# Mixture-of-experts stage: Gelu and the product with the routing weights as one operation of 1024 columns per step instead of two of 512

## The chip, the cores and the metric

The program runs on one core of a Trainium2 chip. The metric is the device time of one launch in microseconds (us). Before the change it is 5696.67 us, the median of three runs that lie between 5692.97 and 5696.88 us.

## The reference

The program computes a whole network on 128 samples of 128 tokens with 64 features. A tokeniser of convolutions comes first, then a layer with L1-distance attention and a routed feed-forward net, then a layer with causal attention and a mixture of experts. Only the last part matters here. Each token is a row of 64 numbers:

```python
logits = tokens @ router_w.T
probs = softmax(logits)
rw, re = top_k(probs, 2)
rw = rw / max(rw.sum(-1), 1e-12)
combine = zeros((N, 8)).at[arange(N)[:, None], re].set(rw)
out = tokens
for e in range(8):
    h = gelu(tokens @ w1[e] + b1[e])
    out = out + combine[:, e:e + 1] * (h @ w2[e] + b2[e])
```

There are 16384 tokens, normalised first, and the result is added to the input. The kernel computes every expert on every token and multiplies by `combine`, which is zero for six of the eight experts.

## The kernel before, in words

`experts` holds the last stage. All activations (`h`) are in SBUF. The stage walks over 8 turns of 16 samples. A turn has 8 steps `k`: two halves of 8 samples, and in each half four pairs of experts (`ep = k % 4`). Two experts of 64 hidden units fill the 128 partitions. A step covers 1024 columns in two blocks `b` of 512. Samples lie in pairs, one on partitions 0 to 63 and one on 64 to 127, so block 0 uses the upper rows of the array and block 1 the lower rows.

The work of a step t and its engines:

- **H**, TensorE, L2030: hidden layer, two products (one for each block) into PSUM banks 0 and 1. It waits until ScalarE has read these banks in the step before (semaphore `hid`).
- **C**, TensorE, L2038: the routing weights, spread over the partitions of each expert by a product with a selection matrix, into banks 2 and 3. It waits until VectorE has read them in the step before (`scaled`).
- **Gelu**, ScalarE, L1975: banks 0 and 1 to `hid`, one operation for each block.
- **S**, VectorE, L1944: `scaled_hid` = `hid` times banks 2 and 3, one operation for each block. It waits for Gelu of its block and for C of its block.
- **O**, TensorE, L2007 (`second`): second layer of the step before, two products into halves of bank 4 (`start` at the first pair, `stop` at the last). It waits for S of its block.

`hid` and `scaled_hid` have two buffers, by `k % 2`. The four PSUM banks of H and C have one each. Each engine runs its instructions in the order written in `step`; engines meet at semaphores alone. On TensorE the order of a step is H(t), C(t), O(t-1), then extras: at k = 1 and 5 the sum of the half (L2050, L2052), at k = 1 the transposed weights (L2056), at k = 0 and 1 transposed tokens of the next turn (L2064), at k = 2 the router's logits of the next turn (L2072), and at k = 0 the routing weights turned (L2020) ahead of H.

Between its products S, VectorE prepares the next turn: from the logits it computes softmax and the two best experts (`front`, k = 2 to 6), and the layer norm of the turn after (`norm`, k = 1, 2, 7). ScalarE computes one exponential per turn at k = 2 (L1994), which needs its table loaded, and Gelu's table is loaded again at k = 3. The first two turns and the last two are written out; the others run in a loop of two turns, where semaphore values come from registers.

In the prediction H(3) means H in step k = 3 of a turn, and so on. The functions that the change touches:

Of the kernel before, what the change touches and what calls it, by code (L numbers as in the profile page):

```python
# [9 lines left out]
ALU = mybir.AluOpType  # L10
ACT = mybir.ActivationFunctionType
# [62 lines left out]
def count(value):  # L74

    return max(value, 0) if isinstance(value, int) else value
# [1674 lines left out]
EP = EXPERTS // 2  # L1751
# [20 lines left out]
def experts(nc, A, h, PS, given):  # L1772
# [8 lines left out]
    with ExitStack() as ctx:  # L1781
        p = Part(nc, ctx, "ex")
        p.mine.append(given.loaded)
        rw, w1, w2, b1, b2, ident, earlier, select_f32 = (
            given.rw, given.w1, given.w2, given.b1, given.b2, given.ident, given.earlier, given.select_f32)
# [15 lines left out]
        hid = p.sb("hid", [P, 2, 2, HALF // 2 * TOK])  # L1801
        scaled_hid = p.sb("scaled_hid", [P, 2, 2, HALF // 2 * TOK])
        oT = p.sb("oT", [P, HALF // 2, TOK])
        s = p.sems(LN_SEMS + "warm x_psum xT x_kept logit_psum max shifted exp total total_inv norm above "
                   "equal tie beaten rank sel sel_sum guarded sel_inv weight high after_high middle parts zeroed converted "
                   "partsT_psum partsT wT_psum wT hid_psum hid c_psum scaled "
                   "oT_psum oT o_psum res out")
        out_v = A.out.rearrange("n t d -> t n d")

        def run(eng, step):  # L1810

            def turn(n, slot):
                for k in range(2 * EP):
                    step(n, slot, k)
            for n in range(-2, 2):
                turn(n, n % 2)
            with eng.Fori(1, TURNS_E // 2 - 1) as i:
                turn(2 * i, 0)
                turn(2 * i + 1, 1)
            for n in range(TURNS_E - 2, TURNS_E + 1):  # L1820
                turn(n, n % 2)

        def there(n):

            return not isinstance(n, int) or 0 <= n < TURNS_E

        def half_ends(n, k):

            return there(n) if k >= EP else there(n - 1)

        with nc.Block() as block:
            @block.sync
            def _(sp):
                with sp.Fori(0, 2 * TURNS_E) as m:
                    sp.wait_ge(s.res, m + 1)
                    sp.dma_start(out_v[:, bass.ds(m * HALF, HALF), :], h[:, bass.ds(m * HALF, HALF), :])\
                        .then_inc(s.out, 16)
                sp.wait_ge(s.out, 16 * 2 * TURNS_E)
# [13 lines left out]
            def _(dve):  # L1852
# [84 lines left out]
                def step(n, slot, k):  # L1937
                    t = 2 * EP * n + k
                    if there(n):
                        for b in range(2):  # L1940
                            dve.wait_ge(s.hid, 2 * t + b + 1)
                            dve.wait_ge(s.c_psum, 2 * t + b + 1)
                            dve.wait_ge(s.oT_psum, count(t - 1))
                            nc.vector.tensor_tensor(scaled_hid[:, k % 2, b], hid[:, k % 2, b], PS[:, 2 + b, :], ALU.mult)\  # L1944
                                .then_inc(s.scaled, 1)
                    if half_ends(n, k) and k % EP == 1:
                        m = 2 * n + k // EP - 1
                        dve.wait_ge(s.o_psum, m + 1)
                        dve.wait_ge(s.x_kept, n + k // EP)
                        hm = h[:, bass.ds(m * HALF, HALF), :]  # L1950
                        nc.vector.tensor_tensor(hm, hm, PS[:, 5, :].rearrange("p (n d) -> p n d", d=D), ALU.add)\  # L1951
                            .then_inc(s.res, 1)
                    if there(n + 1):
                        front(n + 1, 1 - slot, k)
                    if there(n + 2):
                        norm(n + 2, k)

                run(dve, step)

            @block.scalar  # L1960
            def _(act):
                act.wait_ge(given.loaded, 16 * len(given.loads))
                nc.scalar.activation(warm[:], b1[:, 0:1], ACT.Gelu).then_inc(s.warm, 1)

                def step(n, slot, k):
                    t = 2 * EP * n + k
                    if there(n) and k == 0:
                        act.wait_ge(s.partsT_psum, n + 1)
                        act.wait_ge(s.c_psum, count(16 * (n - 1)))
                        nc.scalar.activation(partsT[:, slot, :], PS[:, 7, :], ACT.Copy).then_inc(s.partsT, 1)  # L1970
                    if there(n):
                        for b in range(2):
                            act.wait_ge(s.hid_psum, 2 * t + b + 1)
                            act.wait_ge(s.scaled, count(2 * t + b - 3))
                            nc.scalar.activation(hid[:, k % 2, b], PS[:, b, :], ACT.Gelu, bias=b1[:, k % EP:k % EP + 1])\  # L1975
                                .then_inc(s.hid, 1)
                    if half_ends(n, k) and k % EP == 0:
                        m = 2 * n + k // EP - 1
                        act.wait_ge(s.oT_psum, t)
                        act.wait_ge(s.o_psum, m)  # L1980
                        nc.scalar.activation(oT[:].rearrange("p a t -> p (a t)"), PS[:, 4, :], ACT.Copy).then_inc(s.oT, 1)
                    if there(n + 1) and k in (0, 1):
                        f, c = n + 1, k
                        act.wait_ge(s.x_psum, 2 * f + c + 1)
                        act.wait_ge(s.hid_psum, count(16 * (f - 1)))
                        nc.scalar.activation(xT[:, 1 - slot, 4 * c:4 * c + 4, :].rearrange("p a t -> p (a t)"), PS[:, 6, :],
                                             ACT.Copy).then_inc(s.xT, 1)
                    if there(n) and k == 1:
                        act.wait_ge(s.wT_psum, n + 1)
                        act.wait_ge(s.o_psum, 2 * n)  # L1990
                        nc.scalar.activation(wT[:], PS[:, 7, 0:TOK], ACT.Copy).then_inc(s.wT, 1)
                    if there(n + 1) and k == 2:
                        act.wait_ge(s.shifted, n + 2)
                        nc.scalar.activation(prob[:], prob[:], ACT.Exp).then_inc(s.exp, 1)  # L1994

                run(act, step)

            @block.tensor
# [226 lines left out]
```

## Time and profile before

| | |
|---|---|
| median of three runs | 5696.67 us |
| profiled execution, its own time | 5701.0 us |
| its span, first to last instruction | 5699.3 us |
| TensorE, VectorE, ScalarE busy over the span | 95%, 90%, 89% |
| mean granted TensorE clock | 0.988 |

Most of the time goes to the L1-distance attention, the stages ahead of 5400 us. The experts' steps with Gelu run from about 5443 us to 5692.7 us. The busy shares above are those of the whole span and say little on this stage, so the rows below are of its stretch alone. A row of the timeline gives the start, the length, the engine, the line, and in square brackets how long the engine stood idle ahead of it and what ended that; "x4" in a row of TensorE is two products of two passes each. In the rows that group instructions, the first number behind the bar is busy time, the second the mean length of one.

### The profile page before, as it was taken

The page shows a single profiled execution, that of the slowest core. Times are in us where ns is not written, and L with a number is a line of the kernel's source. Part 1 is how long each engine was busy: PE and PEld are TensorE (multiplying, and loading weights), DVE is VectorE, ACT ScalarE, POOL GpSimd, SP SyncE. Part 2 cuts the span into 40 slices and gives each one's busy share as a digit, 9 for nine tenths or more (in the row PEclk, how much of TensorE's full clock was granted, in tenths as well). Part 3 has the DMA queues.
Part 4 walks back from the last instruction along what each step waited for, and adds up shares of the span by engine and source line. Part 5 has one row for each costly group of instructions (what it writes and reads, how often), then busy time and mean ns, then how long its engine had stood idle before and what let it go on. Part 6 is the DMA issues. An engine that isn't in the chain of part 4 may idle for free. (4 is left out here: it accounts for less than half of the span.)

```text
span 5699.3 us, 133696 instructions
## 1 busy us (share of the span) xinstructions
PE 5389.4 (95%) x50198; PEld 2215.0 (39%) x50198; DVE 5139.8 (90%) x8868; ACT 5061.5 (89%) x7262; POOL 414.4 (7%) x301
## 2 busy tenths in 40 slices
PE   7889999999999999999999999999999879989878
PEld 3433333333333333333333333333333556666533
DVE  5889999999999999999999999999999758888676
ACT  3589999999999999999999999999999649999844
POOL 1100000000000000000000000000000223333320
PEclk9999999999999999999999999999999979999989
DMA  8822222222222222222222222222222200000000
GB/s 150 148 56 69 69 69 66 77 68 69 69 67 76 68 69 69 70 77 65 67 69 72 75 66 68 67 78 69 69 66 68 68 1 1 0 0 0 1 12 19
DMA packets 402341, 342.67 MB, mean 60 GB/s; under 512 B 64722, under 2 KB 373970, under 8 KB 383954
## 3 DMA queue, kind: packets, MB, share of 16 engines
q1 hardware_dynamic: 401090, 332.80, 23.2%
q8 instruction: 410, 6.72, 0.5%
q10 hardware_dynamic: 656, 1.63, 0.2%
q14 instruction: 185, 1.52, 0.1%
HBM read 181.14 MB, written 153.11 MB: 59 GB/s over the span
## 5 line engine op out<-in xcount | busy, mean ns | idle before, releaser
L1324 ACT ACTIVATE arena<-l_qs,l1w_nxh 128x1024 f32<-128x1024 f32 x3712 | 3901.5, 1144 | 94.8 <-PE banks L1344 91.4
L1344 PE MATMUL banks<-arena,l1w_window 128*32 128x512 f32 x32768 | 3600.1, 594 | 59.8 <-DVE arena L1276 29.7
L1276 DVE TENSOR_SCALAR arena<-l_qs,l1w_xT 128x1024 f32<-128x1024 f32 x4480 | 3085.1, 745 | 83.4 <-PE banks L1344 83.1
L1344 PEld LDWEIGHTS banks<-arena,l1w_window 128*32 128x32 f32 x32768 | 1023.3, 110 | 2491.5 <-issue 2178.7
L1615 ACT ACTIVATE ca_pr<-ca_sc,ca_nmax 128x128 f32<-128x128 f32 x1024 | 396.9, 400 | 14.4 <-DVE ca_nmax L1586 14.4
L120 POOL TENSOR_TENSOR rt_ln_rstd<-rt_ln_var,rt_ln_minus_half 128x8 f32<-128x8 f32 x16 | 26.5, 1654 | 4215.9 <-DVE rt_ln_var L110 4215.9
L1537 POOL TENSOR_TENSOR ca_pr<-ca_pr,ca_tot 128x1024 f32<-128x1024 f32 x128 | 242.9, 1898 | 473.8 <-DVE ca_tot L1564 473.8
L1578 DVE TENSOR_TENSOR ca_sc<-banks,arena 128x1024 f32<-128x1024 f32 x128 | 156.7, 1224 | 107.5 <-PE banks L1672 107.5
L1184 DVE SCALAR_TENSOR_TENSOR banks<-banks,l_xterm,l_terms 128x128 f32<-128x128 f32 x768 | 222.8, 352 | 0.0
L1202 DVE TENSOR_TENSOR l1w_a<-l1w_a,l_den 128x512 f32<-128x512 f32 x256 | 175.6, 686 | 44.6 <-issue 44.6
L1615 ACT ACTIVATION_READ_ACCUMULATOR ca_pr<-ca_sc,ca_nmax 128x1 f32 x1024 | 204.2, 199 | 0.0
L1208 DVE STREAM_TRANSPOSE l_aT<-l1w_a 128x512 f32<-128x512 f32 x256 | 180.5, 705 | 0.1
L1191 DVE TENSOR_REDUCE l_den<-l1w_a 128x4 f32<-128x516 f32 x256 | 174.9, 683 | 3.9 <-ACT l1w_a L1299 3.9
L1627 ACT ACTIVATE ca_prT<-banks 128x1024 f32<-128x1024 f32 x128 | 130.9, 1022 | 39.5 <-PE banks L1740 37.7
L1299 ACT ACTIVATE l1w_a<-banks 128x512 f32<-128x512 f32 x256 | 150.0, 586 | 17.9 <-DVE banks L1184 17.9
L1586 DVE TENSOR_REDUCE ca_nmax<-ca_sc 128x8 f32<-128x1024 f32 x128 | 155.1, 1212 | 1.2
L1672 PE MATMUL banks<-ca_k,ca_q 64*128 64x128 f32 x2048 | 151.7, 289 | 0.9 <-issue 0.9
L1175 DVE TENSOR_TENSOR l_v<-banks,l1w_bv 128x1024 f32<-128x1024 f32 x128 | 152.2, 1189 | 0.0
L1688 PE MATMUL banks<-ca_xT,arena 64*128 64x256 f32 x1024 | 138.1, 390 | 6.9 <-DVE ca_k L1582 3.5
L1722 PE MATMUL banks<-ca_prT,ca_v 128*64 128x128 f32 x2048 | 138.5, 277 | 4.7 <-ACT ca_outT L1633 4.6
L1740 PE MATMUL banks<-arena,ca_pr 128*128 128x128 f32 x1024 | 141.6, 281 | 0.0
L1733 PE MATMUL banks<-arena,ca_xT 64*128 64x512 f32 x256 | 73.9, 654 | 71.6 <-ACT ca_k L1642 36.8
(269 smaller groups left out, 4426.7 us busy)
## 6 DMA issues: line engine op xcount, KB each, us to landing
l_bounce<-l1w_a SPq DMA_DIRECT2D x1024, 64.0 KB, 2.1
l_eT<-l_bounce SPq DMA_DIRECT2D x256, 256.0 KB, 3.2
l_by_query<-l_aT SPq DMA_DIRECT2D x1024, 64.0 KB, 2.5
l_aS<-l_by_query SPq DMA_DIRECT2D x64, 1024.0 KB, 4.9
arena<-tok_bounce SPq DMA_DIRECT2D x96, 128.0 KB, 7.5
l1w_xT<-l_x SPq DMA_DIRECT2D x128, 64.0 KB, 4.0
arena<-in_x_rows_dram SPq DMA_DIRECT2D x56, 128.0 KB, 5.0
tok_bounce<-tok_h SPq DMA_DIRECT2D x16, 257.0 KB, 4.0
```

Source lines behind the costliest of these rows:

```text
L1175: nc.vector.tensor_tensor(v[:, b, :], PS[:, 4 + 2 * b:6 + 2 * b, :].rearrange("p a c -> p (a c)"), bv[:], ALU.add).then_inc(s.v, 1)
L1184: nc.vector.scalar_tensor_tensor(out=logits, in0=logits, scalar=xterm[:, bank, c:c + 1], in1=terms[:, c // 2], op0=ALU.subtract, op1=ALU.add)\
L1191: nc.vector.tensor_reduce(den[:, slot, :], a[:, slot, :, 0:T + 1], AX.X, ALU.add).then_inc(s.total, 1)
L1202: nc.vector.tensor_tensor(e, e, spread(den[:, slot, :], 2, T), ALU.mult).then_inc(s.norm, 1)
L1208: nc.vector.transpose(aT[:, slot].rearrange("p a (c k) -> p c a k", c=QUADS), a[:, slot, :, 0:T].rearrange("p c (a r) -> p c a r", r=32)). ...
L1276: nc.vector.tensor_scalar(tiles[:, m, c, :], qs[:, j, :], xT[:, j, 0, key:key + 1], 0.0, ALU.subtract, ALU.max).then_inc(s.tile_vector, 1)
L1324: nc.scalar.activation(tiles[:, m, c, :], qs[:, j, :], ACT.Abs, scale=0.5, bias=nxh[:, j, key:key + 1]).then_inc(s.tile_scalar, 1)
L1344: mm = nc.tensor.matmul(PS[32 * c:32 * c + 32, bank % 2, :], window[:, hh, BANK_QUADS - 1 - kq:BANK_QUADS - 1 - kq + 32], tiles[:, m, :, h ...
L1537: nc.gpsimd.tensor_tensor(pr[:, b], pr[:, b], spread(tot[:, e], 2, TOK), ALU.mult).then_inc(s.norm, 1)
L1578: nc.vector.tensor_tensor(sc[:, e], PS[:, 2:4, :].rearrange("p a (h t) -> p (a h) t", t=TOK), spread(mask[:], 1, HEADS), ALU.add).then_inc ...
L1586: nc.vector.tensor_reduce(nmax[:, e], sc[:, e], AX.X, ALU.max, negate=True).then_inc(s.nmax, 1)
L1615: last = nc.scalar.activation(pr[:, (b + 1) % CG, c, :], sc[:, e, c, :], ACT.Exp, bias=nmax[:, e, c:c + 1], accum_out=tot[:, e, c:c + 1])
```

## The change: one operation of 1024 columns

ScalarE's Gelu reads banks 0 and 1 in one operation and raises `hid` by two at its end; VectorE's product reads banks 2 and 3 in one operation and raises `scaled` by two. Both wait for both blocks. TensorE's code is unchanged. Its waits for `hid` and `scaled` of block 0 keep their values, and these are now reached only with the whole operation.

```diff
                 def step(n, slot, k):
                     t = 2 * EP * n + k
                     if there(n):
-                        for b in range(2):
-                            dve.wait_ge(s.hid, 2 * t + b + 1)
-                            dve.wait_ge(s.c_psum, 2 * t + b + 1)
-                            dve.wait_ge(s.oT_psum, count(t - 1))
-                            nc.vector.tensor_tensor(scaled_hid[:, k % 2, b], hid[:, k % 2, b], PS[:, 2 + b, :], ALU.mult)\
-                                .then_inc(s.scaled, 1)
+                        dve.wait_ge(s.hid, 2 * t + 2)
+                        dve.wait_ge(s.c_psum, 2 * t + 2)
+                        dve.wait_ge(s.oT_psum, count(t - 1))
+                        nc.vector.tensor_tensor(scaled_hid[:, k % 2], hid[:, k % 2], PS[:, 2:4, :], ALU.mult)\
+                            .then_inc(s.scaled, 2)
...
                     if there(n):
-                        for b in range(2):
-                            act.wait_ge(s.hid_psum, 2 * t + b + 1)
-                            act.wait_ge(s.scaled, count(2 * t + b - 3))
-                            nc.scalar.activation(hid[:, k % 2, b], PS[:, b, :], ACT.Gelu, bias=b1[:, k % EP:k % EP + 1])\
-                                .then_inc(s.hid, 1)
+                        act.wait_ge(s.hid_psum, 2 * t + 2)
+                        act.wait_ge(s.scaled, count(2 * t - 2))
+                        nc.scalar.activation(hid[:, k % 2], PS[:, 0:2, :], ACT.Gelu, bias=b1[:, k % EP:k % EP + 1])\
+                            .then_inc(s.hid, 2)
```

VectorE, steps k = 3 and 4 of the second turn, before (`ex_ln_var` belongs to the layer norm, `ex_stat`, `ex_prob` and `ex_tie` to the choice of experts for the next turn):

```order
L1872 TENSOR_SCALAR ex_ln_var<-ex_ln_var 128x16
L1944 TENSOR_TENSOR ex_scaled_hid<-ex_hid,banks 128x512 x2
L1893 TENSOR_REDUCE ex_stat<-ex_prob 128x16
L1895 RECIPROCAL ex_stat<-ex_stat 128x16
L1897 TENSOR_TENSOR ex_prob<-ex_prob,ex_stat 128x128
L1899 TENSOR_TENSOR ex_tie<-ex_prob 128x1024
L1944 TENSOR_TENSOR ex_scaled_hid<-ex_hid,banks 128x512 x2
L1901 TENSOR_TENSOR ex_above<-ex_prob 128x1024
```

The same place with the change:

```order
L1872 TENSOR_SCALAR ex_ln_var<-ex_ln_var 128x16
L1943 TENSOR_TENSOR ex_scaled_hid<-ex_hid,banks 128x1024
L1893 TENSOR_REDUCE ex_stat<-ex_prob 128x16
L1895 RECIPROCAL ex_stat<-ex_stat 128x16
L1897 TENSOR_TENSOR ex_prob<-ex_prob,ex_stat 128x128
L1899 TENSOR_TENSOR ex_tie<-ex_prob 128x1024
L1943 TENSOR_TENSOR ex_scaled_hid<-ex_hid,banks 128x1024
L1901 TENSOR_TENSOR ex_above<-ex_prob 128x1024
```

Nothing changes places; each pair of products has become one. ScalarE, from k = 2 of the last turn but one to the start of the last turn, before:

```order
L1994 ACT_TABLE_LOAD
L1994 ACTIVATE ex_prob<-ex_prob 128x128
L1975 ACT_TABLE_LOAD
L1975 ACTIVATE ex_hid<-banks,arena 128x512 x4
L1981 ACTIVATE ex_oT<-banks 128x512
L1975 ACTIVATE ex_hid<-banks,arena 128x512 x6
L1970 ACTIVATE ex_partsT<-banks 128x512
```

And with the change:

```order
L1992 ACT_TABLE_LOAD
L1992 ACTIVATE ex_prob<-ex_prob 128x128
L1973 ACT_TABLE_LOAD
L1973 ACTIVATE ex_hid<-banks,arena 128x1024 x2
L1979 ACTIVATE ex_oT<-banks 128x512
L1973 ACTIVATE ex_hid<-banks,arena 128x1024 x3
L1969 ACTIVATE ex_partsT<-banks 128x512
```

Here too the sequence is the same, with half as many Gelu operations, 64 in the stage instead of 128.

## Rows read from the trace of the kernel before

**Rows 1.** Windows of four turns and the tail: busy time of each engine, granted clock.
```profile
core 0: us, PE busy (x) PEld busy (x) DVE busy (x) ACT busy (x) POOL busy (x), PEclk, DMA share, GB/s
5442.50:5450.00 7.50, 7.50 (x35) 2.66 (x27) 3.03 (x5) 5.01 (x7) 2.35 (x1) 0.65 0.00 0
...
5581.60:5613.20 31.60, 29.37 (x145) 11.16 (x141) 26.59 (x44) 16.16 (x25) 5.28 (x2) 1.00 0.07 17
...
5644.80:5692.80 48.00, 44.41 (x191) 14.28 (x187) 27.99 (x48) 21.34 (x34) 0.00 (x0) 1.00 0.07 17
```

**Rows 2.** Chain of waits through one turn: start, length, what.
```profile
5584.17 0.08 DVE ex_ln_var L1872
...
5587.67 1.29 DVE ex_scaled_hid L1944 x2
...
5597.40 0.69 DVE ex_scaled_hid L1944
5598.09 0.04 issue
5598.13 0.39 PE banks L2038
5598.52 1.01 PE banks L2007 x4
...
5610.80 1.90 PE banks L2072 x16
5612.70 0.02 issue
5612.73 0.30 DVE ex_stat L1885
```

**Rows 3.** Timeline of ScalarE, then VectorE, in the same turn.
```profile
5582.25 1.28 ACT L1975 ACT_TABLE_LOAD   x1 [0.15 <-PE banks L2030]
5583.54 1.27 ACT L1975 ACTIVATE ex_hid<-banks,arena 128x512 f32<-128x512 f32 x2
...
5584.39 1.29 DVE L1944 TENSOR_TENSOR ex_scaled_hid<-ex_hid,banks 128x512 f32<-128x512 f32 x2
5585.60 0.28 DVE L1893 TENSOR_REDUCE ex_stat<-ex_prob 128x16 f32<-128x128 f32 x1
...
5588.86 1.22 DVE L1901 TENSOR_TENSOR ex_above<-ex_prob 128x1024 f32<-128x1024 f32 x1
5590.00 1.22 DVE L1904 TENSOR_TENSOR ex_tie<-ex_tie,arena 128x1024 f32<-128x1024 f32 x1
...
5593.59 0.68 DVE L1951 TENSOR_TENSOR h<-h,banks 128x512 f32 x1
...
5596.79 1.29 DVE L1944 TENSOR_TENSOR ex_scaled_hid<-ex_hid,banks 128x512 f32<-128x512 f32 x2
```

**Rows 4.** Groups by line and form in 5440 to 5699 us.
```profile
L1944 DVE TENSOR_TENSOR ex_scaled_hid<-ex_hid,banks 128x512 f32<-128x512 f32 x128 | 82.1, 683 | 32.2 <-ACT ex_hid L1975 32.0
L1975 ACT ACTIVATE ex_hid<-banks,arena 128x512 f32<-128x512 f32 x128 | 81.1, 685 | 61.7 <-PE banks L2030 61.6
...
L1981 ACT ACTIVATE ex_oT<-banks 128x512 f32<-128x512 f32 x16 | 9.6, 598 | 9.9 <-PE banks L2007 9.9
```

**Rows 5.** Groups by line of the page: operations of 1024 columns.
```profile
L1578 DVE TENSOR_TENSOR ca_sc<-banks,arena 128x1024 f32<-128x1024 f32 x128 | 156.7, 1224 | 107.5 <-PE banks L1672 107.5
...
L1627 ACT ACTIVATE ca_prT<-banks 128x1024 f32<-128x1024 f32 x128 | 130.9, 1022 | 39.5 <-PE banks L1740 37.7
...
L1175 DVE TENSOR_TENSOR l_v<-banks,l1w_bv 128x1024 f32<-128x1024 f32 x128 | 152.2, 1189 | 0.0
```

**Rows 6.** Timeline of TensorE in the same turn.
```profile
5584.28 1.70 PE L2030 MATMUL banks<-ex_xT,arena 64*128 64x512 f32 x4 [0.58 <-ACT ex_hid L1975]
...
5591.29 1.05 PE L2052 MATMUL banks<-arena,ex_oT 128*128 128x128 f32 x8
...
5597.53 0.39 PE L2038 MATMUL banks<-ex_partsT,ex_select 128*128 128x512 bf16 x1 [1.35 <-DVE ex_scaled_hid L1944]
5598.13 0.39 PE L2038 MATMUL banks<-ex_partsT,ex_select 128*128 128x512 bf16 x1 [0.21 <-DVE ex_scaled_hid L1944]
5598.45 1.08 PE L2007 MATMUL banks<-ex_scaled_hid,arena 128*64 128x512 f32 x4
```

**Rows 7.** Timeline of all engines in a plain step of the last turn.
```profile
5672.61 1.13 PE L2030 MATMUL banks<-ex_xT,arena 64*128 64x512 f32 x4
5673.68 0.61 PE L2038 MATMUL banks<-ex_partsT,ex_select 128*128 128x512 bf16 x2
5673.77 1.27 ACT L1975 ACTIVATE ex_hid<-banks,arena 128x512 f32<-128x512 f32 x2 [1.34 <-PE banks L2030]
5674.21 1.08 PE L2007 MATMUL banks<-ex_scaled_hid,arena 128*64 128x512 f32 x4
5674.49 1.28 DVE L1944 TENSOR_TENSOR ex_scaled_hid<-ex_hid,banks 128x512 f32<-128x512 f32 x2 [1.32 <-ACT ex_hid L1975]
5675.22 1.13 PE L2030 MATMUL banks<-ex_xT,arena 64*128 64x512 f32 x4
5676.28 0.60 PE L2038 MATMUL banks<-ex_partsT,ex_select 128*128 128x512 bf16 x2
```

**Rows 8.** Timeline of the tail and of a first step.
```profile
5442.75 2.08 PE L2030 MATMUL banks<-ex_xT,arena 64*128 64x512 f32 x4
...
5686.58 2.69 PE L2007 MATMUL banks<-ex_scaled_hid,arena 128*64 128x512 f32 x8
5686.87 1.28 DVE L1944 TENSOR_TENSOR ex_scaled_hid<-ex_hid,banks 128x512 f32<-128x512 f32 x2 [1.32 <-ACT ex_hid L1975]
```

## The prediction

> **What bounds the kernel now.** I looked first at the windows, to see how much of the program the change can reach. The stage with Gelu lasts about 250 of 5699 us. One turn takes 31.6 us and TensorE is busy for 29.4 us of it, VectorE for 26.6 us, ScalarE for 16.2 us, at a granted clock of 1.00 [rows 1]. So ScalarE has room, and what it saves in busy time is worth nothing by itself. What counts is when its result arrives.
>
> Next I read the chain of waits through one turn (5581.6 to 5613.2 us), because the averages hide that a turn has two parts. From 5581.1 to 5598.1 us the chain lies nearly all on VectorE: the choice of experts for the next turn and, between its pieces, S(3) to S(6). From 5598.13 us to 5612.70 us it lies on TensorE alone, C(7), O(6) and so on up to the router's logits L2072, and these release VectorE again [rows 2]. The ring closes there, once a turn. So a step has a different limit in each part: in the first VectorE's queue, in the second TensorE's.
>
> **The new durations.** No row has Gelu of 1024 columns from PSUM. A ScalarE copy from PSUM takes 598 ns for 512 columns [rows 4] and 1022 ns for 1024 [rows 5], so 512 further columns add 424 ns. Gelu of 512 takes 685 ns [rows 4], hence 685 + 424 = 1109 ns. Lower bound 1022 ns (the copy itself), upper bound 1270 ns, the pair of now [rows 3]. The start does not move: both blocks of H are done together, since they run in different rows of the array, a whole H taking 1.13 us [rows 7]. So Gelu ends at +1.11 us from its start where it ended at +1.27. Block 0 was free for VectorE at +0.69 and is now free at +1.11.
>
> A product of VectorE with one operand in PSUM takes 1224 ns for 1024 columns, or 1189 ns in another stage [rows 5]. The pair takes 1.28 us now. I take 1.22, since that row has the kinds of operands of S; bounds 1.19 and 1.28. VectorE starts the next instruction somewhat before the end of the last: 5590.00 - 5588.86 = 1.14 us between two starts for 1024 columns, 5585.60 - 5584.39 = 1.21 us for the pair of S [rows 3]. So each merged S gives the rest of VectorE's queue 0.07 us.
>
> The Trainium skill ("VectorE: DVE Perf Modes", the section on the TRN2 errata) says that a VectorE operation pays a fixed cost per instruction, that a tensor_tensor in fp32 takes (N + 151)/0.96 ns, and that many small tiles pay the fixed part each. Its formula gives an estimate of 691 ns and 1224 ns; twice 691 less 1224 is 158 ns a step. The two lengths agree with the rows; the saving does not follow, since the pair overlaps and takes 1.28 us, not 1.38. By the rule, 64 steps would save 10 us; by the rows 64 x 0.07 = 4.5 us at most, and only where VectorE is the limit.
>
> **The first part of a turn, step by step.** Gelu(3) starts at 5583.54 behind the load of its table, and S(3) at 5584.39, in time with VectorE's own queue, which had come free at 5584.25 to 5584.35 [rows 2, 3]. With the change S(3) starts at 5583.54 + 1.11 + 0.03 = 5584.68: 0.29 us later. The 0.03 is what lies in plain steps between the end of Gelu's first block and S: 5673.77 + 0.69 to 5674.49 [rows 7]. In the queue behind S(3) on VectorE are the rest of the softmax, the comparisons and S(4), S(5), S(6), all back to back, so the delay runs through and each merged S takes 0.07 off. Three of them lie ahead of the start of S(6): 0.29 - 0.21 = 0.08 us.
>
> S(6) itself: now its first block releases C(7) at 5597.53 and the second at 5598.13, and O(6) starts at 5598.45, 1.66 us after S(6) [rows 3, 6]. With the change both blocks of C(7) wait for the whole S: 1.22 + 0.05 for the wait, then 0.23 between the two C (an unheld pair: 0.61 in all, 0.39 for one [rows 6, 7]), then 0.31 to O as now (5598.13 to 5598.45 is 0.32 [rows 6]) = 1.81 us. That is 0.15 us more. Sum at O(6): 0.08 + 0.15 = **0.23 us** later per turn. Behind it is TensorE's part, which passes it on to L2072 in full.
>
> Other places in this part: H(4) now waits for one block, starts, waits again and takes 1.70 us instead of 1.13 [rows 6]; with both blocks released at once it ends at Gelu + 1.11 + 0.05 + 1.13 = 2.29 instead of 5585.98 - 5583.54 = 2.44 us. That gains 0.15 us for Gelu(4), but S(4) is due from VectorE's queue more than half a microsecond after it, so it is worth nothing. C(5) and O(4) come some 0.4 us later, and the half's sum behind them now ends at 5591.29 + 1.05 = 5592.34 [rows 6]; VectorE takes it up at 5593.59, behind S(5) [rows 3], so 1.25 us cover the 0.4. If that cover were gone it would cost the 0.4 us.
>
> **The second part.** TensorE runs its steps without a wait. A plain step takes 2.61 us (5672.61 to 5675.22), and C of the next step comes 3.67 us after H [rows 7]. Now S ends at 5674.49 + 1.28 = 5675.77, 0.51 us ahead of that C at 5676.28. With the change it ends at 5673.77 + 1.11 + 0.03 + 1.22 = 5676.13, with the wait of 0.05 at 5676.18: **0.10 us ahead**. The cover holds, if barely: nothing lost. In the loop's turns the steps have extras of 0.4 to 4 us between them, so there is more of it.
>
> **Start and tail.** Seven turns (0 to 6) have the choice of experts: 7 x 0.23 = 1.6 us. The last turn has only plain steps, up to the last S, which nothing covers: Gelu(7) as now, S(7) starts 0.42 us later (1.11 in place of 0.69) and ends at 1.22 instead of 1.28 us, so 0.36 later. O(7) now ends 5686.58 + 2.69 - (5686.87 + 1.28) = 1.12 us behind S [rows 8]; with both blocks released at once they run side by side in 1.08 us, as any O does [rows 7], and 0.05 for the wait: the same. So + 0.36 us at the end.
>
> **Sum:** 1.6 + 0.4 = 2.0 us slower. The profiled execution takes 5701.0 us (span 5699.3 and 1.7 around it), 4.3 us above the median of the runs; against its own time that is 5703.0, a ratio of 1.0004. On the median it is 5696.7 + 2.0 = **5698.7 us**.
>
> **Bounds.** Gelu at 1.02: 0.09 less per turn and at the end. S at 1.19 and VectorE's queue with it: 4 x 0.03 = 0.12 less per turn. Together 0.02 per turn, 0.4 in all. Gelu at 1.27 and S no shorter than the pair: 0.16 + 3 x 0.07 + 0.06 = 0.43 more per turn, 0.66 x 7 = 4.6; the end 0.6; and in the last turn S would come 0.12 us after TensorE, of which half enters each of five plain steps, 0.3. Together 5.5 us. So 5697.1 to 5702.2 us, and the runs of the kernel before differ by 3.9 us and its profiled one lies 4 above.
>
> **Rivals.**
>
> *No loss.* VectorE's queue, not Gelu, keeps the time of S(3): its layer norm ends only 0.05 us ahead of S(3) [rows 2]. If in most turns the queue comes late by 0.3 us more, Gelu is hidden and what is left is 0.15 at C(7) less the three shorter S ahead of S(6): 0.15 - 0.21 = -0.06 us per turn, -0.4 in seven, 0.0 with the tail: 5696.7 us. Against it: the queue ahead of S(3) is released by TensorE's L2072, and the exponential and Gelu's table by VectorE, so both move together.
>
> *The ring closes in every step*, and this makes the kernel slower. If the merged S takes longer than the rows say (an operation over two banks costing more than the sum of two), TensorE stands before C in every step. The price is read from the plain step: the loop from H to C, O and H of the step after next covers two steps, so half of what S is late enters each. It decides at 0.10 us beyond my estimate. To cost over 11.4 us in 64 steps S must end 0.10 + 2 x 0.18 = 0.46 us later than I say. With the whole step in series (the delay of 0.36 in each of 64) it is 23 us, 5720 us. Against it: L1578 reads two banks in 1224 ns, L1627 in 1022 ns [rows 5].
>
> *TensorE's clock falls.* In the stage's first 7.5 us, after a long idle time, the granted clock was 0.65 on the mean, which mixes the levels of 1.2 and 2.4 GHz, and H took 2.08 us instead of 1.13 [rows 1, 8]. If the longer waits at k = 3 to 6 brought the lower level for 3 us in each turn, that would be 1.5 us x 7 = 10 us: 5709 us. The longest such wait is 1.35 us [rows 6] and grows by about 0.1 us; at 1.35 the clock stayed at 1.00 in all turns. The Trainium skill ("TensorE: Matmul & The Clock Gate", the part on oscillation) warns that short idle times between groups of matmuls, with PSUM banks used in turn, can bring the lower clock again and again. The trace so far does not bear this out.
>
> **How the numbers follow.** Forecast 0.78; no loss 0.15; closed ring 0.04; clock 0.03. About 0.2% (11.4 us) is what a measurement can tell from no change. The first two cases and half of the clock's lie within it, the closed ring and the other half beyond: slower 0.05. No case I can work out is faster by 0.2%: even every S saving 0.07 us gives 4.5; 0.01 for what I don't see. Same 0.94. The range takes in the bounds of the forecast and the second case, with the scatter of the runs: 5693 to 5706 us.
>
> **What would show it right or wrong.** Gelu's row at 1.11 us and S at 1.22 for 64 each. In the timeline S(3) about 1.14 us behind Gelu(3); H(4) one group of 1.13 us; the two C(7) together 1.27 us behind the start of S(6). A turn of 31.8 us instead of 31.6 between two logits' steps, and the last turn's plain steps still at 2.61 us. Wrong would be: C waiting for S in plain steps; a turn shorter than 31.6; a granted clock under 1.00 after 5450 us; or a difference ahead of 5440 us larger than that in the stage, since nothing there changed.

## The result

The changed kernel takes 5704.5 us, the median of 15 runs, against 5696.8 us for the kernel before in 16 runs on the same chips. One more run of the changed kernel took 6360.9 us at a mean granted clock of 0.84; it was in a slow state and is left out. The ratio is 1.0014, with a 95% interval of 1.0007 to 1.0020. So the change makes the kernel slower by 4 to 11 us, a small loss, but one clear of the scatter. I had forecast 2.0 us slower, 5698.7 us, in a range to 5706.

The profiled execution of the changed kernel spans 5702.2 us, 2.9 more than before. That difference hides a larger one. From the first H to the last S the stage takes 252.0 us (5439.1 to 5691.1) where it took 245.4 (5442.7 to 5688.2). The stages ahead of it, whose code did not change, were 3.7 us quicker in this execution. In the profiles of this case the stage begins anywhere between 5434.8 and 5446.6 us. So the stage is measured from here on by itself, and within it one turn, from the end of the router's logits to the next such end.

**The profile after.** First the windows of two turns and of a short stretch in the first of them (columns as in [rows 1]):

```profile
5549.60:5581.60 32.00, 27.67 (x133) 10.39 (x131) 24.48 (x32) 14.00 (x16) 5.26 (x2) 0.95 0.07 17
5581.60:5613.70 32.10, 27.97 (x141) 10.65 (x143) 26.20 (x35) 14.92 (x17) 5.28 (x2) 1.00 0.07 16
...
5565.60:5569.00 3.40, 3.40 (x24) 1.01 (x24) 3.08 (x5) 0.08 (x1) 0.00 (x0) 0.50 0.00 0
```

A turn of the loop takes 32.06 us where it took 31.60, and VectorE and ScalarE are busy for less time in it than before: 26.2 and 14.9 us against 26.6 and 16.2 [rows 1]. Less work, longer turn. And one stretch ran at a granted clock of 0.50, the level of 1.2 GHz. The turn in which it lies takes 33.94 us.

Then the groups by line and form, which answer to [rows 4]:

```profile
L1943 DVE TENSOR_TENSOR ex_scaled_hid<-ex_hid,banks 128x1024 f32<-128x1024 f32 x64 | 78.0, 1218 | 46.8 <-ACT ex_hid L1973 39.4 <-PE banks L2005 6.9 <-issue 0.3
...
L1973 ACT ACTIVATE ex_hid<-banks,arena 128x1024 f32<-128x1024 f32 x64 | 71.3, 1114 | 74.7 <-PE banks L2028 62.5 <-issue 6.6 <-DVE ex_scaled_hid L1943 5.6
```

Gelu of 1024 columns takes 1114 ns, S 1218 ns. The forecast had 1109 and 1.22 us. Two operations of 685 and 683 ns each, overlapped to 1.27 and 1.28 us, became 1.11 and 1.22. The operations did shrink as they should. What grew is the idle time ahead of them: 46.8 us ahead of S against 32.2.

Last the timeline of the turn that begins at 5581.7 us, first ScalarE, then VectorE, then TensorE, to be laid beside [rows 3] and [rows 6]:

```profile
5582.93 1.28 ACT L1973 ACT_TABLE_LOAD   x1 [0.25 <-PE banks L2028]
5584.23 1.11 ACT L1973 ACTIVATE ex_hid<-banks,arena 128x1024 f32<-128x1024 f32 x1
...
5585.43 1.22 DVE L1943 TENSOR_TENSOR ex_scaled_hid<-ex_hid,banks 128x1024 f32<-128x1024 f32 x1 [0.50 <-ACT ex_hid L1973]
5586.57 0.28 DVE L1893 TENSOR_REDUCE ex_stat<-ex_prob 128x16 f32<-128x128 f32 x1
...
5597.70 1.22 DVE L1943 TENSOR_TENSOR ex_scaled_hid<-ex_hid,banks 128x1024 f32<-128x1024 f32 x1
...
5585.39 1.13 PE L2028 MATMUL banks<-ex_xT,arena 64*128 64x512 f32 x4 [1.10 <-ACT ex_hid L1973]
...
5599.51 1.08 PE L2005 MATMUL banks<-ex_scaled_hid,arena 128*64 128x512 f32 x4
```

The logits end at 5581.68 in this turn and ended at 5581.09 in the turn shown of before. Counted from there:

| | before | forecast | after |
|---|---|---|---|
| S(3) starts | 3.30 | 3.59 | 3.75 |
| S(6) starts | 15.70 | 15.78 | 16.01 |
| O(6) starts | 17.36 | 17.59 | 17.83 |
| next logits end | 31.60 | 31.83 | 32.06 |

The shape is that of the forecast, with twice the size. S(3) is late, the three shorter S ahead of S(6) give some of it back, the hand-over at C(7) costs 0.15, and TensorE's part passes it all on (14.2 us from O(6) to the logits in both). H(4) is one group of 1.13 us, as said.

### The profile page after: what moved, and what is told of

Same layout as the page of the kernel before. It is cut to its first block and busy times, and to the rows that moved or that the text cites. A ratio compares the mean times of both kernels' runs of the same rounds, so it can differ in the third digit from the quotient of the medians.

```text
span 5702.2 us, 133452 instructions
## 1 busy us (share of the span) xinstructions
PE 5375.4 (94%) x50178; PEld 2208.6 (39%) x50198; DVE 5136.8 (90%) x8804; ACT 5045.8 (88%) x7198; POOL 414.0 (7%) x301
## 5 line engine op out<-in xcount | busy, mean ns | idle before, releaser
L1615 ACT ACTIVATE ca_pr<-ca_sc,ca_nmax 128x128 f32<-128x128 f32 x1024 | 395.8, 397 | 14.2 <-DVE ca_nmax L1586 14.2
```

Of the source, the lines that this page charges most:

```text
L1615: last = nc.scalar.activation(pr[:, (b + 1) % CG, c, :], sc[:, e, c, :], ACT.Exp, bias=nmax[:, e, c:c + 1], accum_out=tot[:, e, c:c + 1])
```

## The experiments

Ten experiments ran. Only e0, e5 and e6 were timed in 10 or 11 runs; of the others there is one execution each, with its profile. The turn is the measure, since most turns of a profile agree to 0.01 us where the whole program scatters by 0.1 to 0.2%. "Written out" are the first two turns after the start, "loop" the four that follow, whose waits count from registers. Long turns are listed apart. The stage runs from the first H to the last S, and its first step falls into TensorE's low clock, so it varies by about 1 us on its own account.

| kernel | written out | loop | stage |
|---|---|---|---|
| before | 31.46 | 31.60 | 245.4 |
| changed | 31.90, 31.93 | 32.06 to 32.19, one 33.94 | 252.0 |
| e0, changed again | 31.91, 31.93 | 32.07 to 32.19, one 32.42 | 250.5 |
| e1, counts by one | 31.69 | 31.93 | 247.4 |
| e2, Gelu merged alone | 31.89 | 31.98 | 249.2 |
| e3, S merged alone | 31.91, 31.98 | 32.12 to 32.24, one 33.99 | 251.3 |
| e4, waits alone | 32.11 | 32.29 | 250.8 |
| e5, surplus products | 31.91, 31.93 | 32.07 to 32.19, one 32.42 | 251.2 |
| e6, S merged at k = 4, 5 | 31.33 | 31.47 to 31.58, one 31.81 | 244.6 |
| e7, code moved | 31.91 | 32.07 | 250.0 |
| e8, before, raised by two | 31.53 | 32.20, 33.34, 33.46, 31.82 | 250.6 |
| e9, raised once | 31.70 | 31.70 | 246.2 |

My theory after the comparison, A: the loss is the later hand-over, as forecast, plus the cost of separate waits. The sequencer is the part of an engine that waits for semaphores and starts its operations. Where Gelu and S raise a semaphore by two, their own wait stands in an instruction of the sequencer ahead of them. The rival, B: an operation over two banks is itself the cost, by its start or its length.

**One part at a time.** In e2 only Gelu is merged:

```diff
-                        for b in range(2):
-                            act.wait_ge(s.hid_psum, 2 * t + b + 1)
-                            act.wait_ge(s.scaled, count(2 * t + b - 3))
-                            nc.scalar.activation(hid[:, k % 2, b], PS[:, b, :], ACT.Gelu, bias=b1[:, k % EP:k % EP + 1])\
-                                .then_inc(s.hid, 1)
+                        act.wait_ge(s.hid_psum, 2 * t + 2)
+                        act.wait_ge(s.scaled, count(2 * t - 2))
+                        nc.scalar.activation(hid[:, k % 2], PS[:, 0:2, :], ACT.Gelu, bias=b1[:, k % EP:k % EP + 1])\
+                            .then_inc(s.hid, 2)
```

> Only Gelu is one operation; the product S stays two of 512. Theory A (later hand-over): S(3) starts 0.45 us later after the logits than in the kernel before (0.29 for the later end, 0.10 and 0.06 for the separate waits), nothing is given back by shorter S, C(7) and O(6) as before: turn 32.05 us. Longest idle time of TensorE stays 1.35 us and the clock at 1.00. Rival (the merged product does all the harm, through C): turn 31.6 us.

Measured: 31.98 us in the loop. S(3) starts 0.39 us later after the logits, not 0.45, and from there to the end of the turn nothing differs from before. All of this part's loss arises at S(3). TensorE's longest wait stays 1.35 us.

In e3 only S is merged:

```diff
-                        for b in range(2):
-                            dve.wait_ge(s.hid, 2 * t + b + 1)
-                            dve.wait_ge(s.c_psum, 2 * t + b + 1)
-                            dve.wait_ge(s.oT_psum, count(t - 1))
-                            nc.vector.tensor_tensor(scaled_hid[:, k % 2, b], hid[:, k % 2, b], PS[:, 2 + b, :], ALU.mult)\
-                                .then_inc(s.scaled, 1)
+                        dve.wait_ge(s.hid, 2 * t + 2)
+                        dve.wait_ge(s.c_psum, 2 * t + 2)
+                        dve.wait_ge(s.oT_psum, count(t - 1))
+                        nc.vector.tensor_tensor(scaled_hid[:, k % 2], hid[:, k % 2], PS[:, 2:4, :], ALU.mult)\
+                            .then_inc(s.scaled, 2)
```

> Only the product S is one operation; Gelu stays two of 512. Theory A: S(3) waits for the second Gelu block, 0.45 us later, gives back 3 x 0.07, and O(6) is 0.15 later: turn 31.6 + 0.45 - 0.20 + 0.15 = 32.0 us, 0.07 more if a separate wait stands ahead of S. Longest idle time of TensorE about 1.9 us. Rival (merged product saves fixed cost on a VectorE-bound stretch): turn 31.3 us.

Measured: 32.12 us, and the rival's gain is nowhere. Either half of the change alone loses about as much as both together, since each delays S(3): the one makes block 0 late, the other makes S wait for block 1.

In e4 the operations stay two of 512, and only the waits ask for both blocks:

```diff
-                            dve.wait_ge(s.hid, 2 * t + b + 1)
-                            dve.wait_ge(s.c_psum, 2 * t + b + 1)
+                            dve.wait_ge(s.hid, 2 * t + 2)
+                            dve.wait_ge(s.c_psum, 2 * t + 2)
...
-                            act.wait_ge(s.hid_psum, 2 * t + b + 1)
-                            act.wait_ge(s.scaled, count(2 * t + b - 3))
+                            act.wait_ge(s.hid_psum, 2 * t + 2)
+                            act.wait_ge(s.scaled, count(2 * t - 2))
...
-                        pe.wait_ge(s.scaled, 2 * t + b + 1)
+                        pe.wait_ge(s.scaled, 2 * t + 2)
...
-                            pe.wait_ge(s.hid, count(2 * t + b - 1))
+                            pe.wait_ge(s.hid, count(2 * t))
...
-                            pe.wait_ge(s.scaled, count(2 * t + b - 1))
+                            pe.wait_ge(s.scaled, count(2 * t))
```

> Two operations of 512 each as before, but every wait asks for both blocks, as the changed kernel does. Theory A (the hand-over is the cost, not the operations): S(3) starts 0.45 us later, nothing is given back, O(6) a further 0.22 later (1.28 + 0.05 + 0.23 + 0.31 = 1.87 against 1.66): turn 32.25 us, above the changed kernel. Rival (operations over two banks are slow): turn 31.6 us.

Measured: 32.29 us, 0.69 above before. S(3) comes 0.49 later and O(6) a further 0.20. This is the clearest result on theory B. With the operations of before, the hand-over alone costs more than the whole change. The merged operations do not add to the loss: with them the turn is 0.23 us shorter again, 0.36 if each raises its semaphore once (e1).

**How the semaphores are raised.** In e1 `hid` and `scaled` count steps:

```diff
-                        dve.wait_ge(s.hid, 2 * t + 2)
+                        dve.wait_ge(s.hid, t + 1)
...
-                            .then_inc(s.scaled, 2)
+                            .then_inc(s.scaled, 1)
...
-                        act.wait_ge(s.scaled, count(2 * t - 2))
+                        act.wait_ge(s.scaled, count(t - 1))
...
-                            .then_inc(s.hid, 2)
+                            .then_inc(s.hid, 1)
...
-                        pe.wait_ge(s.scaled, 2 * t + b + 1)
+                        pe.wait_ge(s.scaled, t + 1)
...
-                            pe.wait_ge(s.hid, count(2 * t + b - 1))
+                            pe.wait_ge(s.hid, t)
...
-                            pe.wait_ge(s.scaled, count(2 * t + b - 1))
+                            pe.wait_ge(s.scaled, t)
```

> The changed kernel, but hid and scaled are raised by one per step instead of two, and every wait counts steps. Theory A (raising a semaphore by two leaves the instruction no room for a wait of its own, so that the sequencer waits in a separate instruction ahead of Gelu and of S): the extra EVENT_SEMAPHORE rows go, Gelu starts 0.12 us after H instead of 0.21, and a turn (end of the router's logits to the next) takes 31.83 us, my forecast's 0.23 above the 31.60 of before. Theory B (the extra wait comes with the operation over two banks, whatever it raises): rows and turn stay as in the changed kernel, 32.06 us.

Measured: in the turns written out 31.69, that is 0.23 above before, the forecast to the hundredth. In the loop 31.93, that is 0.33 above and 0.13 below the changed kernel. In the last step of the stage, which is written out, Gelu starts 0.074 us after the end of H and S 0.033 us after the end of Gelu; in the changed kernel it is 0.123 and 0.089. In the turns written out every point of the forecast is met: S(3) is 0.28 us late, S(6) 0.08 and O(6) 0.23. In the loop 0.10 remained above the forecast, and the rows of one such turn, whose logits end at 5553.53 us, show how it comes about, ScalarE and then VectorE:

```profile
5554.55 1.28 ACT L1973 ACT_TABLE_LOAD   x1
5555.84 1.11 ACT L1973 ACTIVATE ex_hid<-banks,arena 128x1024 f32<-128x1024 f32 x1
5557.16 1.22 DVE L1943 TENSOR_TENSOR ex_scaled_hid<-ex_hid,banks 128x1024 f32<-128x1024 f32 x1 [0.38 <-ACT ex_hid L1973]
```

The load of Gelu's table starts ahead of the end of H(3) instead of behind it, so Gelu(3) starts 2.31 us after the logits, earlier than the 2.45 of before. But S(3) follows the end of Gelu(3) after 0.21 us, where 0.03 are enough in the turns written out. In between, the sequencer's rows have an operation on registers, which computes the count of the next wait.

e9 takes the second raise of H and C away as well:

```diff
                         for b in range(2):
...
-                            nc.tensor.matmul(PS[:, b, :], w1[rows, ep, b, :],
+                            mm = nc.tensor.matmul(PS[:, b, :], w1[rows, ep, b, :],
                                              xT[rows, slot, 4 * hf:4 * hf + 4, :].rearrange("p a t -> p (a t)"),
-                                             start=True, stop=True).then_inc(s.hid_psum, 1)
+                                             start=True, stop=True)
+                        mm.then_inc(s.hid_psum, 1)
...
-                            mm.then_inc(s.c_psum, 1)
+                        mm.then_inc(s.c_psum, 1)
```

> The changed kernel with all four semaphores raised once per step: hid and scaled by one, and TensorE's H and C raised by the second product alone. Against the variant that counts hid and scaled once (31.93 us a turn) it takes away the second raise of H, which Gelu waits for. Theory A: Gelu starts 0.04 us after H in plain steps instead of 0.08, turn 31.85 to 31.93 us. Rival (the 0.08 is the length of a merged operation's start): no change.

In e9 all four semaphores count steps. The tail of its timeline, as [rows 7] and [rows 8] show it of before:

```profile
5689.16 1.13 PE L2028 MATMUL banks<-ex_xT,arena 64*128 64x512 f32 x4
5690.22 0.60 PE L2037 MATMUL banks<-ex_partsT,ex_select 128*128 128x512 bf16 x2
5690.34 1.11 ACT L1973 ACTIVATE ex_hid<-banks,arena 128x1024 f32<-128x1024 f32 x1 [1.49 <-PE banks L2028]
5690.76 1.08 PE L2005 MATMUL banks<-ex_scaled_hid,arena 128*64 128x512 f32 x4
5691.48 1.22 DVE L1943 TENSOR_TENSOR ex_scaled_hid<-ex_hid,banks 128x1024 f32<-128x1024 f32 x1 [1.39 <-ACT ex_hid L1973]
```

And its logits in the chain of waits, one a turn:

```profile
5487.68 1.90 PE banks L2071 x16
5519.38 1.90 PE banks L2071 x16
5551.08 1.90 PE banks L2071 x16
5582.78 1.90 PE banks L2071 x16
```

Gelu starts 0.048 us after H instead of 0.074, S as in e1. Every turn takes 31.70 us, in the loop too. I had said 31.85 to 31.93, so the loop gained more than the raise. Its Gelu(3) starts 2.31 us after the logits, as in e1, so the single raise of H brings nothing there. S(3) follows the end of Gelu(3) after 0.03 us instead of 0.21, since with the counts alike no operation on registers stands between its waits, and 0.06 more is saved ahead of S(6). In these two turns, then, the 0.23 us lie in the operations on registers. The merged kernel is then 0.10 us a turn above before in the loop and 0.24 in the turns written out.

The 0.026 us between e1 and e9 is what one raise less brings. The Trainium skill ("TensorE: Matmul & The Clock Gate", the section on the per-tile semaphore tail) says that raises by products that end together are served one after the other, at about 26 ns each. The two products of an H do end together, and e1 against e9 agrees with that figure.

e8 asks the converse question: the kernel before, operations and hand-over as they were, only every raise by two and every wait doubled.

```diff
-                            dve.wait_ge(s.hid, 2 * t + b + 1)
+                            dve.wait_ge(s.hid, 4 * t + 2 * b + 2)
...
-                                .then_inc(s.scaled, 1)
+                                .then_inc(s.scaled, 2)
...
-                                .then_inc(s.hid, 1)
+                                .then_inc(s.hid, 2)
```

(ScalarE's and TensorE's waits for the two are doubled likewise.)

> The kernel before with nothing changed but the counts: every Gelu and every S raises its semaphore by two instead of one, and all waits for hid and scaled are doubled. Operations and hand-over stay those of before. Theory A (a raise by two puts the instruction's own wait into one of the sequencer): EVENT_SEMAPHORE rows appear ahead of Gelu and S, the first Gelu block of a plain step starts 0.08 us after H instead of 0.03 to 0.04, S 0.09 us after Gelu instead of 0.03, and a turn takes 31.65 to 31.75 us. Rival (the separate waits come with operations over two banks): turns of 31.60 us as before.

Its rows of ScalarE and VectorE, grouped by line, in the stage:

```profile
L1944 DVE TENSOR_TENSOR ex_scaled_hid<-ex_hid,banks 128x512 f32<-128x512 f32 x128 | 82.1, 683 | 38.0 <-ACT ex_hid L1975 36.8 <-PE banks L2038 0.9
L1975 ACT ACTIVATE ex_hid<-banks,arena 128x512 f32<-128x512 f32 x128 | 81.1, 684 | 64.6 <-PE banks L2030 38.7 <-issue 25.8
```

Same counts and lengths as [rows 4], but 25.8 us of ScalarE's idle time now end with "issue", where all ended with TensorE before, and VectorE's idle time ahead of S grew from 32.2 to 38.0 us. In the last step Gelu starts 0.080 us after H (0.031 before) and S 0.088 after Gelu (0.033 before). Theory A is shown for these starts: the raise by two costs about 0.05 us at each of the two, with no operation merged. The turns written out take 31.53 us, 0.07 more. Those of the loop take 31.82 us and more, where I expected 31.65 to 31.75. Two of them contain a stretch at the low clock, and VectorE's sequencer stalled ahead of S(6) in two by 0.4 and 0.1 us. The turn of 31.82 has neither: there again an operation on registers stands between the waits of S(3), which starts 0.12 us later than before.

**The long turn.** Theory C: the turn of 33.94 us holds a fall of the clock behind TensorE's long wait for S(6). It was tried with the same program again, e0:

> The changed kernel once more, for how far its losses repeat. Theory A (late hand-over plus separate waits, 0.46 us a turn) expects turns of 31.9 to 32.06 us again. Theory C (one fall of TensorE's clock, tied to a place in the program, behind a wait of 2.08 us) expects one turn of 33.9 again, the same one. Rival to C (the fall is chance): no long turn, or another one. Median 5 to 9 us above the kernel before.

The timeline of TensorE at C(7), O(6) and the turned routing weights, first in the changed kernel's own profile:

```profile
5565.40 0.86 PE L2036 MATMUL banks<-ex_partsT,ex_select 128*128 128x512 bf16 x2 [2.08 <-DVE ex_scaled_hid L1943]
5566.18 1.98 PE L2005 MATMUL banks<-ex_scaled_hid,arena 128*64 128x512 f32 x4
5568.09 0.65 PE L2018 MATMUL banks<-ex_ident_b,ex_parts 128*32 128x128 bf16 x16
```

And the same view of the same place in e0:

```profile
5564.26 0.60 PE L2036 MATMUL banks<-ex_partsT,ex_select 128*128 128x512 bf16 x2 [2.08 <-DVE ex_scaled_hid L1943]
5564.80 1.08 PE L2005 MATMUL banks<-ex_scaled_hid,arena 128*64 128x512 f32 x4
5565.81 0.44 PE L2018 MATMUL banks<-ex_ident_b,ex_parts 128*32 128x128 bf16 x16
```

The wait of 2.08 us is there both times, O(6) takes 1.98 us in the one and 1.08 in the other, and the turn 33.94 or 32.42. So the two parts come apart. A stall of VectorE's sequencer of 0.34 us ahead of S(6) belongs to the program and repeats. The clock's fall, 1.52 us here, may or may not follow. The profile of e3 has the same wait of 2.08 us and a fall behind it (33.99 us), so of three profiles with this wait two show the fall. Timed, e0 gave a median of 5704.6 us against 5698.4, ratio 1.0014 (1.0005 to 1.0023).

e7 has eight memsets more on VectorE ahead of the loop:

```diff
+                for j in range(8):
+                    nc.vector.memset(rest[:, j, :], 0.0)
                 nc.vector.tensor_copy(select[:], select_f32[:]).then_inc(s.converted, 1)
```

> The changed kernel with eight tiny memsets on VectorE ahead of the stage's loop, which move the loop's code. The long turn begins with a stall of 0.34 us of VectorE's sequencer ahead of S(6), for which the profile shows no wait. If the stall hangs on where the code lies, it moves or goes, TensorE's wait stays under 2 us, and the clock does not fall: no turn of 33.9 us. If stall and fall belong to the merged operations themselves, they stay where they are.

All turns of the loop take 32.07 us, none 32.42, and the last of them has lost its 0.12 us too (32.19 in e0). The stall hangs on the code ahead, not on the merged operation: e6 has one of the same length in the same turn, ahead of an S(3) that is two products of 512. What the sequencer does in it the profile does not show. e5 fills TensorE's wait:

```diff
+                        if k in (7,):
+                            for _ in range(6):
+                                nc.tensor.matmul(PS[:, 6, :], select[:, 2 * hf, ep, :], partsT[:, slot, :],
+                                                 start=True, stop=True)
                         for b in range(2):
                             pe.wait_ge(s.scaled, count(2 * t + b - 1))
```

> The changed kernel with six surplus products of 512 columns on TensorE in step k = 7, between H(7) and its wait for S(6), into a bank that nothing reads then: 1.36 us of work where TensorE stood idle for 1.65 to 2.08 us. Theory C: the clock stays at 1.00 and the turn of 33.94 us shrinks to 32.4 (the 0.34 us of VectorE's stall stay); all other turns keep 32.06. Theory without a clock fall: the turn stays at 33.9 us. If the surplus work itself costs something, all turns grow by the same amount.

The clock stayed at 1.00 in the turns, which are those of e0, where it stayed up without the surplus work. So the profile cannot tell. Timed, the ratio is 1.0008 (0.9999 to 1.0017), lower than the changed kernel's, with overlapping intervals: inconclusive. The six products cost nothing in the turns and 0.7 us in the very last step, where C(7) is not covered.

Is a wait of 2 us what it takes? The windows of e8 (columns as in [rows 1]) have two more stretches at the low clock, in its turns of 33.34 and 33.46 us:

```profile
5567.00:5570.40 3.40, 3.40 (x23) 1.18 (x24) 3.13 (x6) 0.57 (x1) 0.00 (x0) 0.51 0.01 2
...
5601.20:5604.60 3.40, 3.40 (x25) 1.00 (x22) 2.46 (x4) 0.60 (x1) 0.72 (x1) 0.50 0.00 0
```

Ahead of them TensorE had stood idle for 1.45 us and about 1.6 us. In the turn before these two it had waited longer, about 1.8 us, with no fall. In e9 it stands idle for 1.65 us in each of seven turns, and the clock stays at 1.00. The length of one wait does not decide it alone, and what does stays open.

**A merged product where it is due.** e6 is the kernel before with S merged at k = 4 and 5:

```diff
+                        if k in (4, 5):
+                            dve.wait_ge(s.hid, 2 * t + 2)
+                            dve.wait_ge(s.c_psum, 2 * t + 2)
+                            dve.wait_ge(s.oT_psum, count(t - 1))
+                            nc.vector.tensor_tensor(scaled_hid[:, k % 2], hid[:, k % 2], PS[:, 2:4, :], ALU.mult)\
+                                .then_inc(s.scaled, 2)
+                        else:
+                            for b in range(2):
...
```

> The kernel before, with the product S as one operation in steps k = 4 and 5 alone, where VectorE's queue is the limit and Gelu has long been done; Gelu stays two of 512. Theory A: S(3) at its old time, two S shorter by 0.07 each, C(5) and C(6) later but covered by the half's sum and by H: turn 31.60 - 0.13 = 31.47 us, 0.9 us in all, below what the time can tell. Rival (a merged S costs wherever it stands): turn 31.7 us or more.

Its timeline of VectorE around S(4) in the second turn:

```profile
5515.41 1.22 DVE L1899 TENSOR_TENSOR ex_tie<-ex_prob 128x1024 f32<-128x1024 f32 x1
5516.56 1.21 DVE L1944 TENSOR_TENSOR ex_scaled_hid<-ex_hid,banks 128x1024 f32<-128x1024 f32 x1
5517.69 1.22 DVE L1901 TENSOR_TENSOR ex_above<-ex_prob 128x1024 f32<-128x1024 f32 x1
```

The timeline shows S(4) and its neighbours 1.13 to 1.15 us apart from start to start, where the pair took 1.21 [rows 3]. The turn is 31.47 us as expected, 0.13 less, and the stage 244.6, the shortest of all, in spite of one turn with a stall of 0.34. The time cannot tell it from before: ratio 1.0003 (0.9994 to 1.0013).

## Why the prediction was right or wrong

The sign, the class (within 0.2%) and the range held; the ratio's interval lies above 1, where I had 1.0004. That the range held is in part luck. The bounds that I worked out for the change ended at 5.5 us slower, 5702.2 us, and the measured difference is about 8 us. Only the allowance for scatter, up to 5706, took it in. Point by point:

- **Lengths.** Gelu 1.109 forecast, 1.114 measured; S 1.22 and 1.218; 0.07 us given back per S, 0.07 measured between S(3) and the next instruction (1.14 against 1.21). Right.
- **Place of the loss.** S(3) behind the table load, and C(7) with both blocks on S(6). Right, and e2 shows the first alone. The 0.15 at C(7) measured 0.15, and the second part of the turn passed it on in full. Right too. The rival that VectorE's queue hides the later Gelu is out: S(3) starts on Gelu's end in every turn.
- **Size at S(3).** This is the step that failed: 0.29 forecast, 0.45 measured. I took the start from H to Gelu as unchanged ("The start does not move") and 0.03 from Gelu to S, from plain steps of before. Both starts moved. The second raise of H and the separate wait delay the table's load and with it Gelu(3) by 0.10, and S follows Gelu by 0.09. A further 0.07 comes at S(6), in the loop alone: the operations ahead are short there and leave VectorE's sequencer no time to hide its operations on registers and one more wait. 0.23 + 0.10 + 0.06 + 0.07 = 0.46 us a turn of the loop. In the turns written out the loss is 0.44 to 0.47, with 0.15 at Gelu(3), since there the load in the kernel before did not wait for H at all. There e1 and e9 take all but 0.23 and 0.24 of it away. The diff shows the cause in `then_inc(s.hid, 2)`, and I read it as a count only.
- **The seventh turn.** I gave it the loss of the others. It loses 0.59 us: no layer norm stands ahead of S(3) there, so S(3) had started straight behind Gelu's first block, 3.03 us after the logits instead of 3.30, and had more to lose.
- **Plain steps of the last turn.** I had S 0.10 us ahead of C and called the cover bare. The same two terms used it up: one plain step takes 2.68 us instead of 2.61, two steps with extras grow by as much, and the last turn loses 0.2 us up to its last H. The end costs 0.51 (0.36 forecast). In e9 no step of the last turn grows, and the end costs 0.38.
- **The wait at C(7) and the clock.** Wrong in its size: I said the longest wait of 1.35 us would grow by about 0.1. It became 1.65 to 1.73, since C(7) now waits also for what was the second block, 1.85 in one turn and 2.08 with the stall. I gave the fall of the clock 0.03 and 10 us. It came once in the changed kernel's profile and cost 1.5 us, and a granted clock under 1.00 behind the start was one of my own signs of being wrong.
- **Ring closed in every step.** Did not occur; H to H stays at 2.60 to 2.68 us in the plain steps.

In sum the stage grew by 6.6 us: 3.3 for seven turns, 1.9 for the stall and the fall, 0.1 for the longer turn that e7 removes, 0.7 in the last turn and the end, and 0.5 ahead of the first logits, in the slow start. e0 has 5.1 us without the fall. The measured ratio asks for 8 us (4 to 11); the stage explains 5 to 7 of it, and whether falls of the clock in other executions make up the rest was not shown.

## What to carry to other kernels

Merging two operations into one saves what is between them only, 0.07 us on VectorE and 0.16 on ScalarE here, and it moves the moment at which the first half is ready back by the length of the second; read from the chain whether somebody waits for that first half. Merge where the engine's own queue is the limit and its inputs are early (e6), not where it waits for the operation (S(3)) or is waited for (S(6)). And when operations are merged, let their semaphores count once: in the turns written out, raising by two cost as much again as the merge (31.92, 31.69 and 31.46 us). In a loop, let them count alike, so that fewer operations on registers stand between the waits (e9).

## What the runs showed of the hardware

- An instruction that raises a semaphore by two had its own wait in a separate instruction of the sequencer ahead of it, in the rows of the changed kernel and of e8 that I followed: about 0.05 us more from release to start, on ScalarE (0.031 to 0.080) and on VectorE (0.033 to 0.088), with nothing but the counts changed (e8).
- In the loop, an operation on registers between two waits of S(3) put 0.21 us between the end of Gelu and S(3) (e1), against 0.03 without it (e9).
- The load of Gelu's table starts 1.25 us after the logits where the waits of the Gelu stand ahead of it (changed kernel), and at 1.02, ahead of the end of H, where the wait for H is Gelu's own (e1).
- Of two products that end together, the reader that waits for the second raise starts 0.026 us later than one that waits for a single raise (e1, e9).
- VectorE's sequencer stalled for 0.34 us at one place of the loop's first pass (changed kernel, e0), and eight instructions ahead of the loop removed it (e7).
- TensorE's granted clock fell to 0.50 behind idle times of 1.45, 1.6 and 2.08 us in some executions (changed kernel, e3, e8) and stayed at 1.00 behind 1.65 and 2.08 us in others (e0, e9).
